# Attention phase of a four-phase kernel: the routing of the next layer cut into smaller pieces, token normalising and Newton steps on GpSimd, and another order at the end of the phase

### Which function is being tuned?

```python
x = x + attention(layernorm(x), wq, bq, wk, bk, wv, bv, wo, bo, cos, sin)
# attention: scores = q k^T / sqrt(16); p = softmax(scores); o = p v; o @ wo.T + bo
h = layernorm(x)                      # variance, inverse root, normalise
probs = softmax(h @ router_weight)    # [tokens, 8]
_, topk_idx = top_k(probs, 2)         # ties: the lower index first
routing_map = one_hot(topk_idx, 8).sum(axis=1)
local_probs = probs * routing_map
g = silu(h @ w1[e][:, :352]) * (h @ w1[e][:, 352:])
x = x + sum_e (g @ w2[e]) * local_probs[:, e]
x = mamba(x)
x = x + experts(layernorm(x))
```

### What was edited?

The normalising of a token tile (128 x 256) goes from VectorE to the head of each slot of GpSimd. The Newton steps of the router's inverse root go from VectorE to GpSimd for batches 0 to 5, with a seventh instruction. The choice of experts is split into find_best and settle_choice, which stand at four places spread over two slots instead of two places in one. The aggregates of the variances are made tile by tile. The bias is added to the residual one slot earlier. Batches 5 and 6 are routed inside the last two slots and just behind them, in banks of the scores, and the last batch's projection no longer stands behind batch 6's routing products in other banks. One expert's weight split moves from the last slot into that stretch.

```diff
+        def newton(eng, step, n):
+
+            eng.wait_ge(R["r_raw"], n + 1)
+            wait(eng, R["r_norm"], n)
+            step(eng.tensor_scalar(av[:, :], rmv[:, :, 1], 1e-5, None, ALU.add))
+            step(eng.tensor_tensor(tv[:, :], y0[:, :], y0[:, :], ALU.mult))
+            step(eng.tensor_tensor(tv[:, :], tv[:, :], av[:, :], ALU.mult))
+            step(eng.tensor_scalar(tv[:, :], tv[:, :], -0.5, 1.5, ALU.mult, ALU.add))
+            step(eng.tensor_tensor(rsd[:, :], y0[:, :], tv[:, :], ALU.mult))
+            step(eng.tensor_tensor(nb[:, :], rmv[:, :, 0], rsd[:, :], ALU.mult))
+            eng.tensor_scalar(nb[:, :], nb[:, :], -1.0, None, ALU.mult).then_inc(R["r_norm_set"], 1)
+
         def chunk_bank(q):
             return t_ps[:, q % 2, :] if q < 4 else f_ps[:, :]
+
+        def score_bank(i):
+            return s_ps[:, i // 2, i % 2, :]
+
+        last_banks = [f_ps[:, :], t_ps[:, 0, :], t_ps[:, 1, :], score_bank(2)]
...
+            def normalise_tokens(u):
+
+                pool.wait_ge(pool_chain, 5 * u + 5)
+                wait(pool, xT_ps_ready, u)
+                pool.tensor_scalar(xn[:, :], xin[:, u % 4, :], mv[:, u % 4, 0:1], rs[:, u % 4, 1:2], ALU.subtract, ALU.mult).then_inc(xn_ready, 1)
+
+            def merge_heads(u):
+
+                n, r = u // 4, u % 4
+                pool.wait_ge(rsum_ready, u + 1)
+                wait(pool, wo_ready, 4 * (n - 1))
+                oT_u = oT[:, n % 2, r // 2, :].rearrange("p (k j) -> p j k", j=NJ)
+                by_j = lambda ap: ap.rearrange("p (j k) -> p j k", j=NJ)
+                if r % 2 == 0:
+                    pool.tensor_tensor(oT_u, by_j(oc[:, :]), by_j(rsum[:, 1, :]), ALU.mult).then_inc(oT_ready, 1)
+                else:
+                    pool.tensor_tensor(rsum[:, 1, :], oc[:, :], rsum[:, 1, :], ALU.mult).then_inc(odd_ready, 1)
+                    pool.wait_ge(odd_ready, u // 2 + 1)
+                    pool.wait_ge(oT_ready, u)
+                    pool.tensor_tensor(oT_u, oT_u, by_j(rsum[:, 1, :]), ALU.add).then_inc(oT_ready, 1)
+
+            newton_steps = Steps(pool, R["r_newton"], 0)
+            newton_steps.begin(0)
+
             for t in SLOTS:
+                if (u := tile(t + 12)) is not None:
+                    normalise_tokens(u)
+                if (n := batch(t, 9)) is not None:
+                    newton(pool, newton_steps, n)
...
-                if (n := batch(t, 4)) is not None:
+                if (n := batch(t, 3)) is not None:
                     add_bias(n)
...
+                if t == NT - 1:
+                    scatter(NB - 3, 0)
+            scatter(NB - 3, 1)
+            for n in range(NB - 2, NB):
...
+                    if t == NT - 2 and k == 13:
+                        log_var(NB - 2)
+                    if t == NT - 2 and k == 14:
+                        inverse_root(NB - 2)
+                    if t == NT - 1 and k == 0:
+                        exp_logits(NB - 3)
+                    if t == NT - 1 and k in (2, 3, 5, 6):
+                        normalise(NB - 2, (2, 3, 5, 6).index(k))
+                    if t == NT - 1 and k in (10, 12):
+                        copy_rows(NB - 3, k - 10)
+                    if t == NT and k == 0:
+                        exp_logits(NB - 2)
             n = NB - 2
-            for a in range(4):
-                normalise(n, a)
             act.wait_ge(pv_done, 4 * NT)
             experts.load(act, A, 5)
-            exp_logits(n)
             copy_rows(n, 0)
             copy_rows(n, 2)
+            for k in range(4):
+                experts.upper_piece(act, 1, k, 4)
             log_var(n + 1)
             inverse_root(n + 1)
...
-            def choose(n, c):
+            def find_best(n, c):
...
+            def settle_choice(n, c):
+
                 steps(dve.tensor_reduce(rank[:, :], ties[:, :, :], AX.X, ALU.max))
                 steps(dve.tensor_tensor(masks[:, c], ties[:, :, :], per_row(rank[:, :]), ALU.is_equal))
...
+            def choose(n):
+
+                for c in range(2):
+                    find_best(n, c)
+                    settle_choice(n, c)
...
-            def variances(n):
-
-                dve.wait_ge(R["r_stats"], 4 * n + 4)
+            def tile_moments(p):
+
+                n, a = p // 4, p % 4
+                dve.wait_ge(R["r_stats"], p + 1)
                 wait(dve, R["r_norm_set"], n)
-                for a in range(4):
-                    last = dve.bn_aggr(rmv[:, a, :], rstats[:, a, :])
-                last.then_inc(R["r_var"], 1)
+                last = dve.bn_aggr(rmv[:, a, :], rstats[:, a, :])
+                if a == 3:
+                    last.then_inc(R["r_var"], 1)
...
-                if (n := batch(t, 9)) is not None:
-                    newton(n)
                 if (n := batch(t, 12)) is not None:
-                    choose(n, 0)
-                if (u := tile(t + 12)) is not None:
-                    dve.wait_ge(pool_chain, 5 * u + 5)
-                    wait(dve, xT_ps_ready, u)
-                    dve.tensor_scalar(xn[:, :], xin[:, u % 4, :], mv[:, u % 4, 0:1], rs[:, u % 4, 1:2],
-                                      ALU.subtract, ALU.mult).then_inc(xn_ready, 1)
+                    find_best(n, 0)
+                if (n := batch(t, 13)) is not None:
+                    settle_choice(n, 1)
                 max_pair(ahead, 1)
...
-                if (n := batch(t, 8)) is not None:
-                    variances(n)
-                if (n := batch(t, 12)) is not None:
-                    choose(n, 1)
                 if (n := batch(t, 13)) is not None:
-                    places(n)
+                    rank_rows(n, f_ps)
+                if (p := tile(t - 5)) is not None:
+                    tile_moments(p)
...
                 max_pair(ahead, 4)
+                if (n := batch(t, 12)) is not None:
+                    settle_choice(n, 0)
+                if (n := batch(t, 13)) is not None:
+                    places(n)
                 max_pair(ahead, 5)
...
+                if (n := batch(t, 12)) is not None:
+                    find_best(n, 1)
                 max_pair(ahead, 7)
...
-            rank_rows(n - 1, f_ps)
+            for a, bank in ((1, f_ps[:, :]), (2, score_bank(0)), (3, f_ps[:, :])):
+                add_tile(4 * n + a, bank)
+                tile_stats(4 * n + a)
+                tile_moments(4 * n + a)
+                if a == 1:
+                    swap_halves(NT - 3)
+                if a == 2:
+                    take_rows(n - 1, 0, score_bank(2))
+            take_rows(n - 1, 1, score_bank(3))
+            differences(n - 1, score_bank(0))
+            newton(dve, steps, n)
+            shares(n - 1)
+            find_best(n - 1, 0)
+            settle_choice(n - 1, 0)
+            swap_halves(NT - 2)
+            find_best(n - 1, 1)
+            settle_choice(n - 1, 1)
+            take_rows(n, 0, score_bank(2))
+            take_rows(n, 1, score_bank(3))
+            rank_rows(n - 1, score_bank(1))
             places(n - 1)
-            newton(n)
-            take_rows(n, 0, t_ps[:, 1, :])
-            take_rows(n, 1, o_ps[:, :])
-            differences(n, f_ps)
+            differences(n, score_bank(0))
             shares(n)
-            choose(n, 0)
-            choose(n, 1)
+            swap_halves(NT - 1)
+            choose(n)
+            rank_rows(n, score_bank(1))
+            places(n)
             for a in range(4):
-                add_tile(4 * n + 4 + a, s_ps[:, a // 2, a % 2, :])
+                add_tile(4 * n + 4 + a, last_banks[a])
                 tile_stats(4 * n + 4 + a)
-                if a == 1:
-                    rank_rows(n, t_ps[:, 0, :])
-                    places(n)
-            variances(n + 1)
-            newton(n + 1)
-            take_rows(n + 1, 0, s_ps[:, 0, 0, :])
-            take_rows(n + 1, 1, s_ps[:, 0, 1, :])
-            differences(n + 1, s_ps[:, 1, 0, :])
+                tile_moments(4 * n + 4 + a)
+            newton(dve, steps, n + 1)
+            take_rows(n + 1, 0, score_bank(3))
+            take_rows(n + 1, 1, o_ps[:, :])
+            experts.lower_parts(dve, 1)
+            differences(n + 1, score_bank(0))
             shares(n + 1)
-            choose(n + 1, 0)
-            choose(n + 1, 1)
-            rank_rows(n + 1, s_ps[:, 1, 1, :])
+            choose(n + 1)
...
+                    if t == NT - 2:
+                        n = NB - 2
+                        if k == 4:
+                            pe.wait_ge(max_done, 8 * NT)
+                            project_out(4 * n + 2, score_bank(0))
+                        if k == 7:
+                            rows_T(n - 1, 0, score_bank(2))
+                        if k == 8:
+                            f_free = take_bank([(xo_ready, 4 * n + 4)])
+                            project_out(4 * n + 3, f_ps)
+                        if k == 9:
+                            rows_T(n - 1, 1, score_bank(3))
+                        if k == 12:
```

(115 more changed lines are left out.)

### Where does the old version spend its time?

How to read it: one execution, slowest core, us unless ns; L and a number is a source line. 1 busy time by engine, 2 the same in 40 slices (tenths; PEclk the granted TensorE clock), 3 DMA queues, 4 the chain that set the end, 5 groups by cost and what they waited for, 6 DMA issues and landing times.

```text
span 2145.3 us, 32281 instructions
## 1 busy us (share of the span) xinstructions
PE 1894.8 (88%) x9878; PEld 1109.1 (52%) x9878; DVE 1641.0 (76%) x2274; ACT 1283.0 (60%) x2736; POOL 1421.8 (66%) x1198
## 2 busy tenths in 40 slices
PE   3699999999973999984799999999999999779998
PEld 2344444444433999982345353535454544247776
DVE  4688888787744655650699999999999999966664
ACT  3177666676662433335687777777777767734443
POOL 4344445542334344440699999999999999966665
PEclk8599999998885999996899999999999999999999
DMA  5666656555235454560404050405040404200100
GB/s 105 117 108 107 100 101 117 116 116 112 65 116 176 81 92 72 115 138 23 168 0 178 0 178 0 178 0 178 1 178 0 168 0 169 98 30 21 40 30 30
DMA packets 231395, 194.35 MB, mean 91 GB/s; under 512 B 147219, under 2 KB 200235, under 8 KB 230716
## 3 DMA queue, kind: packets, MB, share of 16 engines
q1 hardware_dynamic: 205498, 163.33, 28.9%
q0 software_dynamic: 13296, 17.77, 4.8%
q10 hardware_dynamic: 12434, 11.18, 1.9%
HBM read 138.15 MB, written 54.08 MB: 90 GB/s over the span
## 4 chain that ended last, share of the span: by engine, by line
POOL 34%; PE 12%; issue 7%; ACT 1%; DVE 1%; DMA 0%; POOLq 0%; DVEq 0%; ACTq 0%
POOL mb_dbu L2110 22%; POOL mb_hp L2116 10%; PE mb_da_ps L1922 9%; POOL mb_dtu L2122 1%; PE mb_f_ps L1883 1%; PE mb_f_ps L2352 1%; PE mb_f_ps L2370 0%; PE mb_y_ps L1901 0%; PE mb_f_ps L2356 0%; PE mb_f_ps L2360 0%; PE mb_f_ps L1872 0%; DVE mb_da_ps L2292 0%; DVE mb_hp L2290 0%; ACT mb_res L2186 0%; ACT mb_xin L2189 0%
## 5 line engine op out<-in xcount | busy, mean ns | idle before, releaser
L2110 POOL TENSOR_TENSOR mb_dbu<-mb_dtu,mb_bbc 128x1024 f32<-128x1024 f32 x256 | 598.8, 2363 | 3.6 <-DVE mb_hp L2290 1.5
L523 ACT ACTIVATE ex_plain<-at_t_ps 128x512 f32<-128x512 f32 x512 | 289.4, 595 | 175.0 <-PE at_t_ps L928 169.6
L2292 DVE TENSOR_TENSOR_SCAN mb_da_ps<-mb_da_ps,mb_dbu 128x1024 f32<-128x1024 f32 x160 | 365.4, 2284 | 4.6 <-ACT mb_da_ps L2164 3.3
L2333 PE MATMUL mb_y_ps<-mb_hc,lw_ident 128*128 128x512 f32 x640 | 311.4, 609 | 41.8 <-DVE mb_hc L2299 41.4
L670 DVE TENSOR_REDUCE at_mx<-at_s_ps 128x2 f32<-128x1024 f32 x256 | 310.6, 1218 | 35.0 <-PE at_s_ps L937 33.1
L937 PE MATMUL at_s_ps<-ex_w 48*128 48x512 f32 x512 | 226.4, 505 | 24.1 <-DVE at_mx L670 23.9
L928 PE MATMUL at_t_ps<-ex_w 64*128 64x512 f32 x512 | 219.0, 485 | 12.2 <-ACT ex_plain L523 7.0
L2116 POOL TENSOR_TENSOR mb_hp<-mb_hp,mb_cbc 128x1024 f32<-128x1024 f32 x96 | 226.5, 2359 | 0.0
L2290 DVE TENSOR_TENSOR_SCAN mb_hp<-mb_da_ps,mb_dbu 128x1024 f32<-128x1024 f32 x96 | 218.9, 2280 | 8.9 <-POOL mb_dbu L2110 6.3
L1309 POOL DMA_INDIRECT x<-m_o,m_xs x71 | 113.2, 1594 | 162.6 <-DMA x<-m_o,m_xs 88.3
L2333 PEld LDWEIGHTS mb_y_ps<-mb_hc,lw_ident 128*128 128x128 f32 x640 | 117.7, 191 | 199.4 <-issue 126.1
(11 more groups left out here) (354 smaller groups left out, 4088.6 us busy)
## 6 DMA issues: line engine op xcount, KB each, us to landing
mb_bbc<-mb_scr SPq DMA_DIRECT2D x64, 512.0 KB, 6.0
mb_cbc<-mb_scr SPq DMA_DIRECT2D x64, 512.0 KB, 6.0
ex_w<-at_scr SPq DMA_DIRECT2D x126, 128.0 KB, 3.6
m_xs<-rt_rows SPq DMA_DIRECT2D x71, 129.0 KB
at_scr<-at_qk_hi SPq DMA_DIRECT2D x32, 256.0 KB
ex_w<-at_scr SPq DMA_DIRECT2D x126, 64.0 KB, 3.6
at_scr<-at_qk_lo SPq DMA_DIRECT2D x28, 256.0 KB
at_xin<-in_x SPq DMA_DIRECT2D x32, 128.0 KB, 4.0
```

The costliest lines, as they stand in the source:

```text
L523: act.activation(probs[:, c, h, :], t_ps[:, k % 2, :], ACT.Exp, scale=SCALE).then_inc(exp_done, 1)
L2110: pool.tensor_tensor(dbu[:, q % 3, :, :], dtu_2, bbc[:, 2 * p:2 * p + 2, :], ALU.mult).then_inc(S["dbu_ready"], 1)
L2292: dve.tensor_tensor_scan(da, da, add, 0.0, ALU.mult, ALU.add).then_inc(S["scan_done"], 1)
L2333: last = pe.matmul(y_ps[:, v % 2, :], ident[:, :], src[:, j, :], start=False, stop=(q == tile_last[v] and j == 1))
```

### What were the times without the change?

| | before |
|---|---|
| measured time | 2146.49 us (2145.43 to 2147.81) |
| profiled execution, its own time | 2147.16 us |
| span of the profile | 2145.3 us |
| PE busy over the span | 1894.8 us (88%) |
| DVE busy over the span | 1641.0 us (76%) |
| POOL busy over the span | 1421.8 us (66%) |
| 150 to 300 us: PE, DVE, ACT, POOL busy | 141.60, 125.03, 102.65, 66.74 us |
| 620 to 640 us: PE, DVE, ACT, POOL busy | 13.13, 10.04, 10.07, 3.04 us; granted clock 0.59 |
| 640 to 660 us | 12.42, 11.02, 3.34, 11.78 us; granted clock 0.50 |
| 660 to 700 us | 11.20, 17.01, 12.00, 16.54 us; granted clock 0.54 |
| 700 to 750 us | 47.74, 36.39, 21.84, 18.16 us; granted clock 0.98 |

### Faster or slower?

About level: a run takes 0.26% less time than it did.

The changed kernel took 2140.95 us (median of 20 runs, 2130.43 to 2152.07) where the kernel before took 2147.11 us (median of 20, 2143.97 to 2152.55): a ratio of 0.9974, 95% interval 0.9962 to 0.9987. That is 6 us faster, where 27 us had been forecast, and outside the range given.

The account below looks back on a forecast made before the run. No engine was taken as full in the attention phase; TensorE and VectorE hold each other up through the score banks and one small bank. 2146.5 - 14 (slots) - 13 (hand-over) = about 2120 us, range 2103 to 2139 us.

Parts of the forecast that it names:

- The gain inside the slots: Attention slots: earlier bias, relief of VectorE and spread choice save 3.5 us in four slots, 14 us taken over some five groups.
- The earlier bias: Ahead of a batch's first add: the 2.15 us wait falls to the usual half microsecond, 1.6 us in four slots.
- The tokens leaving VectorE: Each slot: normalising takes 0.41 us off VectorE; half counted, as VectorE has idle time in light slots.
- the Newton steps on GpSimd: Attention slots: 1.2 us leaves VectorE; with the token normalising 2.8 us in four slots, half counted, 1.4 us.
- the spread choice: Attention slots: spreading the choice of experts over two slots gives about 0.5 us in four slots.
- Token normalising on GpSimd as pure relief: Attention slots: the sum counted only VectorE's saving, half of 0.41 us a slot, and no cost on GpSimd.
- The strongest way to the other side: In-order GpSimd delivers tokens and Newton results late, holding TensorE's queue: 1.5 us in 32 slots, 48 us, time 2167 us.
- The end: Behind the slots: batch 6 routed earlier lets the last projection start at once; 13 us of a 15.5 us wait gained.

### Why was the prediction wrong?

The direction was right and the size was not: 27 us faster was forecast (2120 us, range 2103 to 2139 us), 6 us was measured (2140.95 against 2147.11 us, ratio 0.9974, interval 0.9962 to 0.9987). The main cause of the outcome is that moved work made two new stalls: the first exponential came 9.5 us late, and slot 29 (the third slot from the last) grew by 6.5 us. With the warm-up's token normalising back on VectorE and the first expert's low parts moved away from the choice of experts, the kernel took 2123.82 us, ratio 0.9877 (0.9826 to 0.9929). That this is close to the 2120 us forecast is partly luck, since parts of the forecast were too small and others too large, as the points below say.

- **The gain inside the slots: right in kind, the match in size partly luck.** The forecast took 3.5 us in every four slots, 14 us in all. The four slots that it was read from went from 71.63 to 67.89 us, 3.7 us, but nearly all of that lies in one of them, slot 13, which fell from 20.6 to 16.7 us as the wait for the bias and 6.8 us at the lower clock went. With nothing but the bias earlier it fell to 16.3 us. Slots 0 to 28 gained 24.6 us in the profiled execution (489.4 to 464.8 us), the fastest of 20, and 13.8 to 23.0 us in the four other traces with the same code in these slots (two of them without the weight splitting at the end of slot 28). Most of this spread is clock: by the clock that the traces record, these slots spent 54.6 us at 1.2 GHz before, and 21.1 to 47.8 us in the five traces after. An estimate at equal clock: a slot of 17.3 us takes 21.3 us when 10.2 us of it are at 1.2 GHz, 0.39 us more for each us at the lower clock; with that taken off, the gain is 11.0 to 11.5 us in all five traces, a little under the 14 us.
- **What it was made of: the bias too small, the rest too large.** The earlier bias was priced at 1.6 us in four slots, a part of the 14 us. Alone it made the kernel 11.2 us faster, 2136.99 us, the largest single part: 6.8 us in slots 0 to 28 (8.1 us by the same estimate) and 3.5 us at the end, for which the sum had no term. There the bias of the last batch (2.33 us on GpSimd) had held up a small Newton step on VectorE for 2.26 us, which takes 0.17 us without it. The tokens leaving VectorE were priced at half of 0.41 us a slot; moved alone they shortened slots 0 to 28 by 1.8 us of 489.4 (2.2 us by the estimate) and made the kernel 7 us slower, 2154.76 us. That leaves about 1 us for the Newton steps on GpSimd and the spread choice together; neither was tried alone.
- **Token normalising on GpSimd as pure relief: the failed step.** The sum held no cost for it, since VectorE's saved time was looked at only in the full slots. In the warm-up, before the first exponential, the chain of small steps for each tile sets the pace: GpSimd's five steps for one tile, its normalising of the tile before (1.23 us instead of 0.40), the transpose, the copy and the next aggregate became one loop, 5.08 us a tile instead of 2.14 us. The first exponential came at 104.9 us instead of 95.4 us. With the warm-up's tokens back on VectorE alone it came at 97.3 us, and the kernel took 2130.16 us, 10.8 us less than the changed one. The strongest way to the other side had named this very delay, late tokens from GpSimd, but priced it at 1.5 us in each of 32 slots instead of in the warm-up only.
- **The choice in smaller pieces, counted as 0.5 us gained in four slots: one piece landed beside a long GpSimd instruction.** Two steps of 0.19 us took 1.25 and 2.41 us beside the 4.96 us of weight splitting on GpSimd, TensorE waited, and the clock went to 1.2 GHz for 10.2 us. Slot 29 took 21.2 us instead of 14.7 us. With the splitting moved away from there, slot 29 took 14.4 us, and the kernel 2133.50 us, 7.5 us less. GpSimd's Newton steps, moved there by the same change, also had to wait for the splitting; which of the two delays cost more was not measured.
- **The end: 13 us forecast, 15.0 us gained behind the slots, 6.9 us given back ahead of them.** The forecast had batch 6's routing leave the end and took its new place as free. In slots 30 and 31 TensorE has 160 products instead of 131, and they took 37.9 us instead of 31.0 us: the first of them 2.4 us more at full clock, the second 4.5 us more with 17.6 us at 1.2 GHz instead of 9.7 us. How much of the second is the clock and how much the added work is not shown. With the old end put back the kernel took 2149.07 us, 8.1 us more by the medians and 4.7 us by the ratios, with intervals that overlap.
- **The remaining distance between 2130 and 2141 us goes with half clock.** Four of the 20 executions had a mean granted clock of 0.943 to 0.950 and took 2130 to 2133 us, the profiled one among them; fourteen had 0.936 to 0.942 and took 2139 to 2147 us, and two had 0.932 and took over 2151 us. In the four other traces with the same slots' code, one to three of slots 11, 15 and 19 took 20.2 to 21.3 us with 6.8 to 10.2 us at 1.2 GHz, instead of 17.3 us. Why these windows come in some executions and not in others stays open.

### What carries over to other kernels?

Before moving an operation to an idle engine, follow it through every phase in which it runs, the filling of the pipeline above all: there each engine's queue order turns side-by-side chains into one loop, and average idle time does not show it. Before placing small two-input VectorE steps, look at what long GpSimd instruction runs in the same moment. Try the cheapest piece of a large change alone: here one line, an addition placed one slot earlier, brought 11.2 us of a whole that brought 6 us.

### What did the runs show of the hardware that had not been expected?

GpSimd took 1.22 us for a subtract and multiply by two row scalars on 128x256, VectorE 0.41 us. Small VectorE instructions with two SBUF inputs beside GpSimd's 2.5 us ones ended only with them (1.25 and 2.41 us), a one-input reduce in between did not (0.17 us). But one input is no safeguard: a 128x4 TENSOR_SCALAR took 2.26 us instead of 0.17 us beside a GpSimd addition of 2.33 us. The half-clock windows (TensorE's clock at 1.2 GHz) move: with the whole change they left slots 9, 13 and 17 and came up in some of 11, 15 and 19, at 2.8 to 4.0 us each.
